# Routed experts in trios: two visits of 256 slots and one of 128 slots with the operands swapped

## The edit

Slots are padded to 128 per expert instead of 256. There are always 48 visits in 16 trios: two PAIR visits of 256 slots, one SINGLE visit of 128. In a SINGLE visit the tokens' 128 columns are stationary and the 352 weight columns move, so gate and up come out with tokens on partitions; the activation is then turned by three transposes (after gate of the next step) before it is split, and down has one tile of tokens in place of two. The routing arithmetic has more small steps, and the loops over the routed stage hold three visits in a body.

```diff
-ROUTED = N * TOPK // TS + XP - 1
+HALF = TS // 2
+TRIOS = 16
+ROUTED = 3 * TRIOS
+PAIR_SLOTS = 2 * TRIOS * TS
+OUT_SLOTS = PAIR_SLOTS + TRIOS * HALF
...
+        hS = s.sb("hS", [P, 2, EC, HALF], F32R)
...
-                return ROUTE
+                return SINGLE if (n - R0) % 3 == 2 else PAIR
...
-            def flip(n):
+            def flip(n, this):
 
                 pe.wait_ge(x_loaded, 16 * n + 16)
                 if not isinstance(n, int) or n > R0:
                     pe.wait_ge(hT_ready, n - R0)
-                for tile in range(2):
+
+                if not isinstance(n, int) or n > 1:
+                    pe.wait_ge(act_split, n - 1)
+                if this == SINGLE:
                     for c in range(EC):
-                        bank, col = flip_bank[c // 2], (c % 2) * TS + tile * P
-                        last = nc.tensor.transpose(bank[:, col:col + P], x_rows[:, tile, c * P:(c + 1) * P],
+                        last = nc.tensor.transpose(flip_bank[0][:, c * P:(c + 1) * P], x_rows[:, 0, c * P:(c + 1) * P],
                                                    ident[:, :])
...
+            def turn_act(n, q):
+
+                pe.wait_ge(act_ready, n + 1)
+                for it, k in inner_tiles(SINGLE):
+                    last = nc.tensor.transpose(flip_bank[1][0:k, it * P:(it + 1) * P],
+                                               flat(act_full)[:, it * P:it * P + k], ident[:, :])
+                last.then_inc(act_turned, 1)
...
-                for it, k in inner_tiles(this):
-                    cols = slice(it * P, it * P + k)
+                if this == SINGLE:
                     for c in range(EC):
-                        last = matmul3(nc, inner(banks, it, k), w[:, HI, c, cols], w[:, LO, c, cols],
-                                       hT_of(n, HI, slice(c, c + 1)), hT_of(n, LO, slice(c, c + 1)),
-                                       c == 0, c == EC - 1)
+                        last = matmul3(nc, banks[0][:, 0:WI], hS[:, HI, c, :], hS[:, LO, c, :],
+                                       w[:, HI, c, 0:WI], w[:, LO, c, 0:WI], c == 0, c == EC - 1)
...
-                for tile in range(2):
+                for tile in range(1 if this == SINGLE else 2):
...
+            def step(n, at, phases, counting):
                 _, before, this, after = phases
                 widen(n, this, g_w, g_ready, gate_bank, silu_ready, gate_done)
+                if before == SINGLE:
+                    turn_act(n - 1, trio(at, -1))
                 widen(n, this, u_w, u_ready, up_bank, act_ready, up_done)
...
-            def act_high(n, this):
+            def act_high(n, this, q=None):
+                if this == SINGLE:
+                    act.wait_ge(act_turned, q + 1)
+                    act.wait_ge(down_done, n)
+                    nc.scalar.activation(act_w[:, HI, 0:2, 0:HALF], turned(0, 2, P), ACT.Copy)
+                    nc.scalar.activation(act_w[0:WI - 2 * P, HI, 2:3, 0:HALF], turned(2, 3, WI - 2 * P),
+                                         ACT.Copy).then_inc(act_hi, 1)
+                    return
...
+                    with eng.Fori(0, times) as m:
+                        for k in range(period):
+                            body(m * period + (first + k), (first + k, m), *traits[first + k])
```

More of the change, by code:

```diff
@@ L1599, in experts @@
     BATCHES = N // TS
-    ROUTE = "routed"
+    PAIR, SINGLE = "pair", "single"
+    ROUTES = (PAIR, SINGLE)
+    CHUNKS = N // HALF
     IT = 3
@@ L1641, in experts @@
         count = s.sb("count", [P, XP])
-        tile_starts = s.sb("tile_starts", [P, N // TS])
-        used = s.sb("used", [P, XP, N // TS])
+        tile_starts = s.sb("tile_starts", [P, CHUNKS])
+        used = s.sb("used", [P, XP, CHUNKS])
         tiles = s.sb("tiles", [P, XP])
+        pairs = s.sb("pairs", [P, XP])
+        odd = s.sb("odd", [P, XP])
         one_row = s.sb("one_row", [P, XP])
-        tiles_to = s.sb("tiles_to", [P, XP])
+        pairs_to = s.sb("pairs_to", [P, XP])
+        odd_to = s.sb("odd_to", [P, XP])
+        paired = s.sb("paired", [P, 1])
+        lead = s.sb("lead", [P, 1])
+        limit = s.sb("limit", [P, XP])
         base = s.sb("base", [P, XP])
+        shift = s.sb("shift", [P, XP])
+        over = s.sb("over", [P, NT, XP])
         place = s.sb("place", [P, NT, XP])
@@ L1650, in experts @@
         place_k = s.sb("place_k", [P, NT, TOPK])
-        tile_ids = s.sb("tile_ids", [P, ROUTED])
-        past = s.sb("past", [P, ROUTED, XP])
-        owner = s.sb("owner", [P, ROUTED])
+        pair_ids = s.sb("pair_ids", [P, 2 * TRIOS])
+        half_ids = s.sb("half_ids", [P, TRIOS // 2, 2])
+        unit_ids = s.sb("unit_ids", [P, TRIOS])
+        past = s.sb("past", [P, 2 * TRIOS, XP])
+        owner = s.sb("owner", [P, 2 * TRIOS])
+        lone = s.sb("lone", [P, TRIOS])
+        in_pair = s.sb("in_pair", [P, TRIOS])
         flip_bank = [s.bank(f"flip{k}") for k in range(2)]
@@ L1706, in fresh @@
         def fresh(before, this):
-            return this is not None and (this == ROUTE or this != before)
+            return this is not None and (this in ROUTES or this != before)
         def load_index(n, this):
-            if this == ROUTE:
+            if this in ROUTES:
                 return n - (R0 - SHARED // 2)
@@ L1716, in width, with trio @@
         def width(this):
-            return WI if this == ROUTE else min(WP, WS - this * WP)
+            return WI if this in ROUTES else min(WP, WS - this * WP)
         def inner_tiles(this):
             return [(it, min(P, width(this) - it * P)) for it in range(-(-width(this) // P))]
+        def trio(at, d=0):
+            base_step, more = at
+            return (base_step + d - R0) // 3 + more
         def runs(eng, body, own=lambda n: None):
@@ L1727, in runs @@
             while first < STEPS:
[L1728 to L1732, removed]
-                else:
-                    with eng.Fori(first, to) as n:
-                        body(n, *traits[first])
-                first = to
+                for period in (1, 3):
+                    times = 1
+                    while traits[first:first + period] == traits[first + times * period:first + (times + 1) * period]:
+                        times += 1
+                    if times > 1:
+                        break
+                if times == 1:
+                    body(first, (first, 0), *traits[first])
+                    first += 1
+                    continue
+                if period == 1:
+                    with eng.Fori(first, first + times) as n:
+                        body(n, (first, 0), *traits[first])
+                else:
+                    with eng.Fori(0, times) as m:
+                        for k in range(period):
+                            body(m * period + (first + k), (first + k, m), *traits[first + k])
+                first += times * period
         def hT_of(n, part, chunks=slice(0, EC)):
@@ L1752, in both, with turned @@
             return views
+        def turned(first, to, rows_of):
+            return flip_bank[1][0:rows_of, first * P:to * P].rearrange("p (i n) -> p i n", n=P)
         def halves(this):
@@ L1759, in _, with load_x @@
         def _(sp):
[L1760 to L1765, removed]
+            def load_x(n, this, q):
+                if this in ROUTES:
+                    if this == PAIR:
+                        dst = x_rows[:, :, :]
+                        src = slot_rows[0:PAIR_SLOTS, :].rearrange("(s k t p) e -> s k p t e", k=2, t=2, p=P)[
+                            bass.ds(q[0], 1), q[1], :, :, :].rearrange("s p t e -> (s p) t e")
+                    else:
+                        dst = x_rows[:, 0, :]
+                        src = slot_rows[PAIR_SLOTS:OUT_SLOTS, :].rearrange("(s p) e -> s p e", p=P)[
+                            bass.ds(q[0], 1), :, :].rearrange("s p e -> (s p) e")
                     if not isinstance(n, int) or n > R0:
@@ L1789, in load_w, with store_y @@
                 src = routed[bass.ds(e, 1), :, part[0], part[1]].rearrange("x p c n -> (x p) c n") \
[L1790 removed]
+                    if this in ROUTES else shared[this, :, part[0], part[1]]
                 sp.dma_start(raw[:, part[0], part[1]], src).then_inc(loaded, 16)
[L1793 to L1794 removed]
+            def store_y(n, this, q):
+                if this == PAIR:
+                    src = y[:, :, :]
+                    dst = slot_out[0:PAIR_SLOTS, :].rearrange("(s k t p) e -> s k p t e", k=2, t=2, p=P)[
+                        bass.ds(q[0], 1), q[1], :, :, :].rearrange("s p t e -> (s p) t e")
+                else:
+                    src = y[:, 0, :]
+                    dst = slot_out[PAIR_SLOTS:OUT_SLOTS, :].rearrange("(s p) e -> s p e", p=P)[
+                        bass.ds(q[0], 1), :, :].rearrange("s p e -> (s p) e")
                 sp.wait_ge(down_read, n + 1)
[L1796 removed]
+                sp.dma_start(dst, src).then_inc(y_stored, 16)
             def store_out(pair):
```

(129 more changed lines are left out.)

39 lines of the change are left out of this document (23 added, 16 removed).

## The program it belongs to

```python
def _L0_ffn_ref(hidden_states, router_w, w_gate, w_up, w_down, sh_gate, sh_up, sh_down, sh_gate_w):
    B, S, H = (2, 512, 512)
    E, K = (16, 4)
    I_MOE, I_SH = (352, 1408)
    ...
    logits = h @ router_w.T
    probs = jax.nn.softmax(logits.astype(jnp.float32), axis=-1)
    top_vals, top_idx = jax.lax.top_k(probs, K)
    top_vals = top_vals / jnp.maximum(top_vals.sum(-1, keepdims=True), 1e-09)
    comb = jnp.zeros((N, E), h.dtype).at[jnp.arange(N)[:, None], top_idx].add(top_vals)
    g = jnp.einsum('nh,ehi->eni', h, w_gate)
    u = jnp.einsum('nh,ehi->eni', h, w_up)
    y = jnp.einsum('eni,eih->enh', jax.nn.silu(g) * u, w_down)
    routed = jnp.einsum('enh,ne->nh', y, comb)
    shared = jax.nn.silu(h @ sh_gate) * (h @ sh_up) @ sh_down
    sg = jax.nn.sigmoid(h @ sh_gate_w)
    return (routed + sg * shared).reshape(orig)
```

## Where the time went without the edit

| | us |
|---|---|
| time, median of 3 (2443.8 to 2448.59) | 2443.84 |
| span of the profiled execution | 2445.3 |
| TensorE matmul busy over the span | 2294.9 (94%) |
| VectorE busy over the span | 1409.2 (58%) |
| ScalarE busy over the span | 1011.3 (41%) |
| first and last start of the 47 copies of a routed result | 1639.0, 2261.1 |

### Profiler output for the unedited kernel

How to read it: one execution, slowest core, us unless ns; L and a number is a source line. 1 busy time by engine, 2 the same in 40 slices (tenths; PEclk the granted TensorE clock), 3 DMA queues, 4 the chain that set the end, 5 groups by cost and what they waited for, 6 DMA issues and landing times. The chain is left out here.

```text
span 2445.3 us, 41090 instructions
## 1 busy us (share of the span) xinstructions
PE 2294.9 (94%) x14032; PEld 2021.1 (83%) x14032; DVE 1409.2 (58%) x2484; ACT 1011.3 (41%) x2099; POOL 459.4 (19%) x445
## 2 busy tenths in 40 slices
PE   3899999999999999996869799999999999999997
PEld 2788878887888888884757599999999999999986
DVE  5555565556655665555667454256666666665455
ACT  2444444444444544443432212145555555554111
POOL 1222222222222222221024106400000000000343
PEclk9999999999999999996989899999999999999998
DMA  7322132223211300000134327558777777877565
GB/s 282 114 69 68 54 119 69 69 69 120 75 54 59 103 35 34 34 17 23 46 110 129 134 112 287 208 171 244 239 244 242 241 242 240 242 240 249 166 230 206
DMA packets 155218, 347.69 MB, mean 142 GB/s; under 512 B 9377, under 2 KB 92961, under 8 KB 142497
## 3 DMA queue, kind: packets, MB, share of 16 engines
q1 hardware_dynamic: 144928, 313.49, 40.0%
q0 software_dynamic: 10240, 33.56, 4.0%
HBM read 250.02 MB, written 87.56 MB: 138 GB/s over the span
## 5 line engine op out<-in xcount | busy, mean ns | idle before, releaser
L73 PE MATMUL attn_bank<-weights_w,weights_xt 128*128 128x512 f32 x768 | 311.2, 405 | 13.2 <-PEq L54 7.4
L75 PE MATMUL attn_bank<-weights_w,weights_xt 128*128 128x512 f32 x768 | 304.4, 396 | 0.0
L74 PE MATMUL attn_bank<-weights_w,weights_xt 128*128 128x512 f32 x768 | 303.8, 396 | 0.0
L771 POOL TENSOR_TENSOR attn_rms<-attn_sums,all_neg_half 128x4 f32<-128x4 f32 x128 | 132.4, 1035 | 767.7 <-DVE attn_sums L637 767.7
L73 PE MATMUL moe_gate<-moe_hT,moe_g_w 128*128 (+2 forms) x916 | 258.5, 282 | 10.3 <-DVE moe_g_w L2007 10.3
L74 PE MATMUL moe_gate<-moe_hT,moe_g_w 128*128 (+2 forms) x916 | 258.9, 283 | 0.0
L75 PE MATMUL moe_gate<-moe_hT,moe_g_w 128*128 (+2 forms) x916 | 258.8, 283 | 0.0
L75 PE MATMUL moe_up<-moe_hT,moe_u_w 128*128 (+2 forms) x916 | 258.8, 283 | 0.0
L74 PE MATMUL moe_up<-moe_hT,moe_u_w 128*128 (+2 forms) x916 | 258.2, 282 | 0.0
L73 PE MATMUL moe_up<-moe_hT,moe_u_w 128*128 (+2 forms) x916 | 258.0, 282 | 0.0
L555 ACT ACTIVATE attn_probs<-attn_bank,attn_neg_max 128x256 f32<-128x256 f32 x256 | 119.1, 470 | 292.7 <-DVE attn_neg_max L660 292.7
(11 more groups left out here) (269 smaller groups left out, 5558.5 us busy)
## 6 DMA issues: line engine op xcount, KB each, us to landing
moe_d_raw<-in_w_down SPq DMA_DIRECT2D x47, 768.0 KB, 5.3
moe_g_raw<-in_w_gate SPq DMA_DIRECT2D x47, 704.0 KB, 6.1
moe_u_raw<-in_w_up SPq DMA_DIRECT2D x47, 704.0 KB, 5.6
moe_hT<-xt_scratch SPq DMA_DIRECT2D x32, 1024.0 KB, 5.5
weights_xt<-xt_scratch SPq DMA_DIRECT2D x31, 1024.0 KB, 6.6
slot_rows<-attn_zeros SPq DMA_DIRECT2D x24, 1024.0 KB, 8.5
moe_x_rows<-slot_rows SPq DMA_DIRECT2D x47, 512.0 KB, 4.6
slot_out<-moe_y SPq DMA_DIRECT2D x47, 512.0 KB, 6.0
```

The lines of the kernel that those rows point to most:

```text
L73: nc.tensor.matmul(out, a_hi, b_lo, start=start, stop=False)
L74: nc.tensor.matmul(out, a_lo, b_hi, start=False, stop=False)
L75: return nc.tensor.matmul(out, a_hi, b_hi, start=False, stop=stop)
L771: nc.gpsimd.tensor_tensor(rms[:, n, :], sums[:, n, :], neg_half[:, 0:HG], ALU.pow).then_inc(rms_ready, 1)
```

## Measured

Run time went down by 2.5%.

The kernel with the change takes 2384.66 us (median of 4 runs, 2378.63 to 2391.66), the kernel before, measured beside it, 2446.22 us (2443.8 to 2449.2): a ratio of 0.975, 95% interval [0.9727, 0.9772], or 61.6 us less. The profiled execution of the new kernel is its fastest, with a span of 2376.8 us.

A forecast was written before the change was run, and what follows sets the result against it. The prediction took TensorE to bound the routed stage. From 2443.8 us it took off 94 us of TensorE work, added 40 us of waits and 5 us of routing arithmetic: 2395 us, range 2362 to 2428.

The forecast's parts named there:

- TensorE sets the routed stage: Routed stage: TensorE bounds it, busy for all of 622 us; 94 us less if TensorE stayed full.
- What a matmul costs: Routed stage matmuls: time by columns plus about 0.012 us; 352 columns cost 0.159 us, a trio 33.8 us.
- The waits that come back: Routed stage: down-weights wait 0.5 to 1 us, LO tokens 1 to 2 us late; 2.5 us a trio, 40 us.
- The routing arithmetic: Routing arithmetic: it gets longer with the change and adds 5 us.
- The way to the other side: Routed stage: single-buffered chain keeps each of 48 visits at 13.5 us, giving 2457 us; chance of slower 0.06.

## Afterwards

### Why the prediction was right, and where its steps were off

The forecast was 2395 us in 2362 to 2428, faster; measured were 2384.66 us against 2446.22.

**TensorE sets the routed stage.** This step, that the length of the stage goes by TensorE's work in it, is right. Before the change TensorE was busy for all of 622 us there, while the DMA engines were busy for 0.79 of it. The main cause of the gain: TensorE has less work. A trio costs it 33.9 us in place of 40.7 for three visits, and of these 6.8 us 4.7 reach the clock, since a trio takes 36.0 us. Over the whole routed stage that is 649.1 us before and 587.4 after, 61.8 us less, as much as the whole kernel gained (61.6). With the narrower padding kept and the operands put back as they were, the kernel took 2421.2 us: padding brings 24.3 us, the swap 36.6. With 512 KB more moved per trio and the same matmuls, a trio grew by only 0.47 us, so saved traffic is the smaller part at most.

**What a matmul costs.** The step took time by moving columns plus 0.012 us: 0.159 us for 352 columns, 33.8 us for a trio. The trace has 0.161 and 33.9. The two readings that it starts from, 0.233 us for 512 columns and 0.119 for 256, do not give the 0.012: a line through them has 0.005 us on top and 0.162 us at 352. And the seven transposes, put at 0.9 us, take 0.61 (four 0.36, three 0.25), while a PAIR visit takes 13.56 us and not 13.5: that the sum comes within 0.1 us is in part luck. The rule does not reach down to 128 columns: there a matmul costs 0.11 us with 128 stationary columns and 0.08 with 96, not 0.065. This is why it was worth making the weights the moving side: 12 matmuls of 352 columns do in 1.93 us what 36 of 128 do in 3.65. The Trainium skill, "TensorE: Matmul & The Clock Gate", section "LDWEIGHTS (loading the stationary operand)", gives the nanoseconds of a weight load as its columns divided by 1.2; by that an estimate is 107 ns for 128 columns and 80 ns for 96. The trace agrees in the distance from start to start, 0.11 and 0.08 us; the shown length of such a load is 0.19 and 0.17 us.

**The waits that come back.** Predicted were a wait for the down weights in the SINGLE step (0.5 to 1 us), a late LO part of the tokens in the step after (1 to 2 us), 2.5 us a trio with jitter, 40 us in all. Measured were 0.75 and 1.33 us, 2.08 a trio, 33 us in all: this term was 7 us too large. The first came for the reason given, the down weights' chain of 5.3 us against a shorter gate, up and flip. The reason given for the second was wrong. It was to be ScalarE, standing still until the turned activation is there and then late with a row of work. ScalarE did stand still (1.07 us), but ahead of the tokens it was idle again, 1.35 us, waiting for the flip. What the gate waits for is the chain flip, HI, LO of its tokens, 2.9 us from the last flip's end to LO's, with only the halved down, 2.1 us, in parallel. With that down doubled the wait vanished, and 2.1 us of added matmuls cost 0.69 us a trio.

**The routing arithmetic.** 5 us were added for its longer chains; nothing of it shows. VectorE's work in the stretch from 1390 to 1605 us grew from 82.1 to 90.2 us, but from the first expert matmul to the first routed result it is 231.0 us before (1408.0 to 1639.0) and 231.1 after (1402.5 to 1633.6): nothing of it reached TensorE there. The forecast gain was 49 us, the measured one 61.6. Of the 12.8 us between them the waits are 7 and this term 5. The times themselves lie only 10 us apart because the sum starts from 2443.8 us, and the kernel before took 2446.2 beside the new one.

**The way to the other side.** The rival was a chain of load, HI, LO and next load that holds every visit at 13.5 us, and 2457 us for the kernel. It did not bind: three visits fit in 36.0 us. It is not far below, though. With the LO parts behind both waits left out the trio went to 34.9 us and not to 33.9, and 47 of the 48 copies of results were waiting for the store before them, in place of 32.

### What to carry to other kernels

Where the moving side is as short as the stationary one, swap the operands before counting on a smaller tile: with 128 tokens moving, a tile half as large cost 0.11 us a matmul after 0.119, and only the swap made it cheap (12 matmuls in 1.93 us in place of 36 in 3.65). In a software pipeline, work that is cut from one visit also shortens the cover of its neighbours' conversion chains: list for each wait what lies between its producer and its use, and take the measured chain (here 2.9 and 5.3 us) against the new cover. Take the gain from the period of the changed loop: it read 35.98 or 36.01 us by two ways of counting, while whole executions of that kernel differed by 13 us.

### What the runs showed of the hardware

The unchanged stages in front differ between executions by more than some of the effects here: the first expert matmul started at 1402.5 us in one trace and 1411.4 in another. One load of the attention stage (the last of weights_xt) starts from 1057.0 to 1057.5 us in the traces of the kernel before and of the four experiments, but at 1052.4 in that of the kernel with the change, which so was ahead by 4.8 us already; why is not known. The rest of the differences arises behind it, where TensorE is often idle. There the granted clock lies between its levels of 1.2 and 2.4 GHz on average and is not the same in each run (windows of 20 us from 1100 to 1140 us: 0.61 and 0.70 of full speed in the kernel before, 0.77 and 0.66 in the one with the change). That the clock makes the differences is not shown. In the routed stage it stayed at 1.00, through the two waits of 0.75 and 1.33 us in each trio too: these gaps cost only themselves.

A store of results, from its issue to its landing, took about 6.1 us for 512 KB, almost half of a visit, and still 4.9 us for 256 KB. With one result buffer that was enough for the next copy to wait for it 32 times (129.3 us of ScalarE's idle time in all). TensorE's two waits hardly felt it: ScalarE was idle again, for the flip, ahead of the tokens of the first, and the copy at the head of the other's chain waited for TensorE and not for a store. Only when the store of the SINGLE visit was made as large as the others did that chain grow later, and the trio by 0.47 us.
